# A one-core vision block: attention steps in another order, top-list merge by masks, and the last normalisation in two groups of tiles

### What is the reference?

```python
h = patchify(x) @ W.T + b                      # 784 tokens of 192 features (16 images of 49 tokens)
h = layernorm(h + attention(h))                # 12 heads of 16, causal within an image, decayed sums
scores = sigmoid(h @ gate_weight.T)            # 16 experts
topk_score, topk_ids = top_k(scores.T, 98)     # each expert picks its 98 tokens
xg  = h[topk_ids]
out = einsum(silu(xg @ Wg) * (xg @ Wu), Wd) * topk_score[..., None]
y   = zeros.at[topk_ids].add(out)              # scatter-add over the 16 experts
out = layernorm(h + y + (silu(h @ Ws_g.T) * (h @ Ws_u.T)) @ Ws_d.T)
```

### What was edited?

Attention: on TensorE `turn_o` moves behind `turn_h1` and `turn_qk` in each step of the loop; on VectorE the mask goes ahead of `normalise_o`, and `sum_squares(3)` moves ahead of `variance_o(0)`; on ScalarE the copy of the turned queries and keys goes ahead of a square root, the copies of two small PSUM results of the second half of the tiles move there from VectorE, and GpSimd clips the norms one step earlier.

Merge: the values are turned, copied and reversed while the last token numbers are still being looked up. Two masks say which half won each place. The turned token numbers are multiplied by the masks, and two matmuls that accumulate in PSUM (one with the identity, one with the reversal) give the row. The down products of the fourth shared tile are cut in three parts, which stand between these matmuls.

Tail: tiles 0 to 3 and 4 to 6 are read back, added, measured, normalised and stored as two groups. ScalarE normalises the first group and one tile of the second, VectorE two tiles; the epsilon is added by the square root's bias. Two waits on input loads are also put together into one.

```diff
 YT = 112
 NY = TOKENS // YT
-NY_DVE = 4
...
 
             for k, (to, rows) in enumerate(((y, y_even), (y_2, y_odd))):
                 sp.wait_ge(y_add[k], 16 * (E // 2 - 1))
-                sp.dma_start(to[:, :, :], rows.rearrange("(p t) d -> p t d", t=NY)).then_inc(y_in[k], 16)
+                for g, part in enumerate(GROUPS):
+                    sp.dma_start(to[:, part, :], rows.rearrange("(p t) d -> p t d", t=NY)[:, part, :]).then_inc(y_in[k][g], 16)
...
-            for part, done in ((slice(0, NY_DVE), y_norm), (slice(NY_DVE, NY), y_norm_act)):
-                sp.wait_ge(done, part.stop - part.start)
-                sp.dma_start(out_rows[:, part, :], y_n[:, part, :]).then_inc(y_out, 16)
+            sp.wait_ge(y_norm_act, GROUPS[0].stop)
+            sp.dma_start(out_rows[:, GROUPS[0], :], y_n[:, GROUPS[0], :]).then_inc(y_out, 16)
+            sp.wait_ge(y_norm, NY - GROUPS[1].start - 1)
+            sp.wait_ge(y_norm_act, GROUPS[0].stop + 1)
+            sp.dma_start(out_rows[:, GROUPS[1], :], y_n[:, GROUPS[1], :]).then_inc(y_out, 16)
...
+                shared_down_part(j, 0, FSK)
+
+            def shared_down_part(j, f0, f1):
+                for f in range(f0, f1):
                     last = pe.matmul(bank[BASE_BANKS[j]][0:TT, 0:D], hsT[:, f, j * TT:(j + 1) * TT], wsd_sb[:, f, :],
                                      start=(f == 0), stop=(f == FSK - 1))
-                last.then_inc(shared_y, 1)
+                if f1 == FSK:
+                    last.then_inc(shared_y, 1)
...
                 attend(i - 1)
-                turn_o(i - 2)
                 turn_h1(i - 4)
                 turn_qk(i + 1)
+                turn_o(i - 2)
                 project_o(i - 3)
...
-            for j in range(NH):
-                shared_down(j)
-
-            def by_rank(at, tops):
+            def by_rank(b, tops):
                 flat = lambda ap: ap.rearrange("p a b -> p (a b)")
                 both = ident[0:64, 0:64].rearrange("p (a b) -> p a b", a=2)[:, :, 0:E]
                 for k in range(2):
                     rows = slice(64 + 32 * k, 96 + 32 * k)
-                    pe.matmul(bank[3][32 * k:32 * k + 32, at:at + 2 * E], flat(tops[rows, 0:CALLS, :]), ident[rows, rows],
+                    pe.matmul(bank[b][32 * k:32 * k + 32, 0:2 * E], flat(tops[rows, 0:CALLS, :]), ident[rows, rows],
                               start=True, stop=True)
...
+                pe.matmul(bank[b][64:96, 0:2 * E], flat(tops[0:64, 0:CALLS, :]), both, start=True, stop=True)
+                return pe.matmul(bank[b][96:CAP, 0:2 * E], tops[0:64, CALLS, 0:CAP - 96], both, start=True, stop=True)
+
+            for j in range(NH - 1):
+                shared_down(j)
             pe.wait_ge(top_vals, 2)
-            by_rank(0, top_val)
+            by_rank(3, top_val).then_inc(val_psum, 1)
+            pe.wait_ge(base_ready, NH - 2)
+            shared_down_part(NH - 1, 0, 1)
+            pe.wait_ge(valT_ready, 1)
+            pe.matmul(bank[2][0:CAP, 0:2 * E], rev, val_T[:, :, :], start=True, stop=True).then_inc(rev_psum, 1)
+            shared_down_part(NH - 1, 1, 2)
             pe.wait_ge(top_ready, 1)
-            by_rank(2 * E, top_row).then_inc(top_psum, 1)
-
-            pe.wait_ge(topT_ready, 1)
-            pe.matmul(bank[2][0:CAP, 0:2 * E], rev, top_T[:, 1:4:2, :], start=True, stop=True).then_inc(rev_psum, 1)
+            pe.wait_ge(up_s_ready, 2 * FSK - 1)
+            by_rank(4, top_row).then_inc(top_psum, 1)
+            shared_down_part(NH - 1, 2, FSK)
+            pe.wait_ge(won_ready, 1)
+            pe.matmul(bank[3][0:CAP, 0:E], ident[0:CAP, 0:CAP], won_row[:, 0, :], start=True, stop=False)
+            pe.matmul(bank[3][0:CAP, 0:E], rev, won_row[:, 1, :], start=False, stop=True).then_inc(row_psum, 1)
             for j in range(NT // 2, NT):
                 shared_down(j)
-            keep_busy(2, 5)
+            keep_busy(1, 5)
...
             exp_s(1)
             act.activation(o_var[:, SMALL - 1, 0:1], eps, ACT.Sqrt)
             square_o(0)
+            copy_qkT(3)
             root_o(0)
-            copy_qkT(3)
+            root_norm(1)
+            copy_es_last()
             square_o(1)
             copy_oT(0)
             root_o(1)
-            root_norm(1)
             copy_qkT(4)
+            copy_cum_last()
             copy_oT(1)
             square_o(2)
             for i in range(4, NT - 1):
                 root_r(i - 4)
                 root_o(i - 2)
                 normalise_r(i - 4)
-                copy_oT(i - 2)
                 copy_h1T(i - 4)
                 copy_qkT(i + 1)
+                copy_oT(i - 2)
...
+            act.wait_ge(val_psum, 1)
+            act.copy(val_T[:, :, :].rearrange("p a b -> p (a b)"), bank[3][0:CAP, 0:2 * E]).then_inc(valT_ready, 1)
             copy_base(3)
-            act.wait_ge(top_psum, 1)
-            act.copy(top_T[:, :, :].rearrange("p a b -> p (a b)"), bank[3][0:CAP, 0:4 * E]).then_inc(topT_ready, 1)
             act.wait_ge(pick_ready, 1)
-            act.activation(score[:, :], pick[:, 0, :], ACT.Sigmoid).then_inc(score_ready, 1)
+            act.activation(score[:, :], best[:, :], ACT.Sigmoid).then_inc(score_ready, 1)
 
...
-            act.wait_ge(y_var, 1)
-            act.activation(std2[:, 1, :], std2[:, 0, :], ACT.Sqrt).then_inc(y_std, 1)
+
+            def root_y(g):
+                act.wait_ge(y_var, g + 1)
+                act.activation(std2[:, 0, GROUPS[g]], mv2[:, GROUPS[g], 1], ACT.Sqrt, bias=cst[0:YT, C_EPS:C_EPS + 1])\
+                    .then_inc(y_std, 1)
+
+            def normalise_y(t):
+                act.activation(y_n[:, t, :], y[:, t, :], ACT.Identity, bias=std2[:, 2, t:t + 1],
+                               scale=std2[:, 1, t:t + 1]).then_inc(y_norm_act, 1)
+
+            root_y(0)
             act.wait_ge(y_rstd, 1)
-            for t in range(NY_DVE, NY):
-                act.activation(y_n[:, t, :], y[:, t, :], ACT.Identity, bias=std2[:, 3, t:t + 1],
-                               scale=std2[:, 2, t:t + 1]).then_inc(y_norm_act, 1)
+            for t in range(GROUPS[0].stop):
+                normalise_y(t)
+            root_y(1)
+            act.wait_ge(y_rstd, 2)
+            normalise_y(GROUPS[1].start)
...
             for j in range(NT - 2):
-                if j == 2:
+                if j == 1:
                     clip_norm(1)
...
-            pool.wait_ge(y_in[0], 16)
-            pool.wait_ge(y_in[1], 16)
-            for t in range(NY):
-                pool.tensor_tensor(y[:, t, :], y[:, t, :], y_2[:, t, :], ALU.add).then_inc(y_pair, 1)
+            for g, part in enumerate(GROUPS):
+                pool.wait_ge(y_in[0][g], 16)
+                pool.wait_ge(y_in[1][g], 16)
+                for t in range(part.start, part.stop):
+                    pool.tensor_tensor(y[:, t, :], y[:, t, :], y_2[:, t, :], ALU.add).then_inc(y_pair, 1)
...
             mask(2)
+            sum_squares(3)
             variance_o(0)
             combine(1)
             normalise_o(0)
             mask(3)
-            copy_es(1)
-            sum_squares(3)
             variance_o(1)
             combine(2)
             normalise_o(1)
             invert_norm(1)
-            copy_cum(1)
             variance_r(0)
             variance_o(2)
             for i in range(4, NT - 1):
                 scale_r(i - 4)
+                mask(i)
                 normalise_o(i - 2)
-                mask(i)
                 combine(i - 1)
...
             dve.wait_ge(rev_psum, 1)
-            va, ia = top_T[:, 0, :], top_T[:, 2, :]
-            vb, ib = bank[2][0:CAP, 0:E], bank[2][0:CAP, E:2 * E]
-            dve.tensor_tensor(pick[:, 0, :], va, vb, ALU.max).then_inc(pick_ready, 1)
-            dve.tensor_tensor(pick[:, 1, :], va, vb, ALU.is_ge)
-            link(dve.tensor_tensor(pick[:, 2, :], ia, ib, ALU.subtract))
-            link(dve.tensor_tensor(pick[:, 3, :], pick[:, 2, :], pick[:, 1, :], ALU.mult))
-            link(dve.tensor_tensor(pick[:, 4, :], pick[:, 3, :], ib, ALU.add))
-            dve.tensor_copy(row_i[:, :], pick[:, 4, :]).then_inc(row_ready, 1)
+            dve.tensor_tensor(won[:, 0, :], val_T[:, 0, :], bank[2][0:CAP, E:2 * E], ALU.is_ge)
+            link(dve.tensor_tensor(won[:, 1, :], val_T[:, 1, :], bank[2][0:CAP, 0:E], ALU.is_gt))
+            dve.wait_ge(top_psum, 1)
+            dve.tensor_tensor(won_row[:, :, :].rearrange("p a b -> p (a b)"), bank[4][0:CAP, 0:2 * E],
+                              won[:, :, :].rearrange("p a b -> p (a b)"), ALU.mult).then_inc(won_ready, 1)
+            dve.tensor_tensor(best[:, :], val_T[:, 0, :], bank[2][0:CAP, E:2 * E], ALU.max).then_inc(pick_ready, 1)
+            dve.wait_ge(row_psum, 1)
+            dve.tensor_copy(row_i[:, :], bank[3][0:CAP, 0:E]).then_inc(row_ready, 1)
+            link(dve.tensor_copy(row_f[:, :], bank[3][0:CAP, 0:E]))
...
-            for t in range(NY + 1):
-                if t < NY:
-                    dve.wait_ge(y_pair, t + 1)
```

(123 more changed lines are left out.)

2 lines of the change are left out of this document (removed).

### What did one profiled run look like?

How to read it: one execution, slowest core, us unless ns; L and a number is a source line. 1 busy time by engine, 2 the same in 40 slices (tenths; PEclk the granted TensorE clock), 3 DMA queues, 4 the chain that set the end, 5 groups by cost and what they waited for, 6 DMA issues and landing times.

```text
span 223.6 us, 5027 instructions
## 1 busy us (share of the span) xinstructions
PE 206.3 (92%) x1942; PEld 173.5 (78%) x1942; DVE 143.1 (64%) x340; ACT 97.9 (44%) x219; POOL 93.6 (42%) x113
## 2 busy tenths in 40 slices
PE   7999999978989999999999999999999999999920
PEld 3545554867879986558879999999999999999820
DVE  5353587989977983999535473837374647466482
ACT  2022464453444467334535545536362626364402
POOL 9011333966944200333287774423324242424060
PEclk9999999999999999999999999999999999999995
DMA  6999999100111112210146999999999991104403
GB/s 195 402 311 396 412 413 376 41 4 3 34 34 31 34 48 82 83 28 18 57 121 220 335 341 320 399 304 342 290 317 319 331 337 21 11 7 121 121 0 108
DMA packets 16661, 41.19 MB, mean 184 GB/s; under 512 B 3527, under 2 KB 8252, under 8 KB 16638
## 3 DMA queue, kind: packets, MB, share of 16 engines
q1 hardware_dynamic: 13932, 38.20, 48.2%
q0 software_dynamic: 2560, 2.66, 6.5%
q10 hardware_dynamic: 146, 0.01, 0.0%
HBM read 36.59 MB, written 3.66 MB: 180 GB/s over the span
## 4 chain that ended last, share of the span: by engine, by line
PE 79%; DVE 8%; DMA 5%; ACT 3%; issue 2%; POOL 0%; POOLq 0%; ACTq 0%; SPq 0%; DVEq 0%
PE banks L752 19%; PE banks L744 10%; PE banks L764 9%; PE banks L587 7%; PE banks L448 5%; PE banks L528 5%; PE banks L405 4%; PE banks L605 4%; PE banks L436 3%; PE banks L557 2%; PE banks L416 2%; DMA y_odd_rows<-o_exp,row_i 2%; DVE pT L1265 2%; DMA y<-y_odd_rows 2%; PE banks L511 2%
## 5 line engine op out<-in xcount | busy, mean ns | idle before, releaser
L752 PE MATMUL banks<-xT,w_sb 128*128 128x98 f32 x384 | 46.3, 277 | 0.0
L752 PEld LDWEIGHTS banks<-xT,w_sb 128*128 128x128 f32 x384 | 44.2, 192 | 0.9
L1437 DVE TENSOR_TENSOR hidT<-silu_g,banks 128x490 f32<-128x490 f32 (+2 forms) x32 | 13.5, 458 | 28.4 <-ACT silu_g L1002 28.4
L1002 ACT ACTIVATE silu_g<-banks 128x490 f32<-128x490 f32 (+2 forms) x32 | 12.6, 415 | 40.9 <-PE banks L752 40.9
L1442 DVE TENSOR_TENSOR wd_lo<-w_sb,wd_hi 128x1152 fp32r<-128x1152 f32 x16 | 21.7, 1358 | 6.5 <-ACT wd_hi L1008 6.1
L1148 POOL DMA_INDIRECT y_odd_rows<-o_exp,row_i x7 | 16.6, 2374 | 18.3 <-DVE o_exp L1455 17.9
L744 PE MATMUL banks<-xT,w_sb 64*128 64x98 f32 x384 | 23.6, 275 | 0.5 <-ACT xT L993 0.5
L744 PEld LDWEIGHTS banks<-xT,w_sb 64*128 64x128 f32 x384 | 22.2, 188 | 1.5 <-issue 0.7
L1148 POOL DMA_INDIRECT y_even_rows<-o_exp,row_i x7 | 11.0, 1578 | 27.8 <-DVE o_exp L1455 22.6
L1138 POOL DMA_INDIRECT xg<-h_rows,row_i x16 | 18.2, 1138 | 9.7 <-DVE row_i L1417 5.1
L1008 ACT CAST wd_hi<-w_sb 128x1152 fp32r<-128x1152 f32 x16 | 18.4, 1149 | 4.4 <-PE banks L764 4.4
(11 more groups left out here) (188 smaller groups left out, 377.8 us busy)
## 6 DMA issues: line engine op xcount, KB each, us to landing
w_sb<-w_exp SPq DMA_DIRECT2D x16, 1728.0 KB, 9.5
x_sb<-x SPq DMA_DIRECT2D x6, 392.0 KB, 6.1
wproj_sb<-w_proj SPq DMA_DIRECT2D x2, 396.0 KB, 6.3
h_rows<-h SPq DMA_DIRECT2D x8, 73.5 KB
y_even_rows<-h SPq DMA_DIRECT2D x8, 73.5 KB
y_odd_rows<-y_base SPq DMA_DIRECT2D x2, 294.0 KB
y<-y_even_rows SPq DMA_DIRECT2D x1, 588.0 KB, 4.0
y<-y_odd_rows SPq DMA_DIRECT2D x1, 588.0 KB, 4.0
```

Of the source, the lines that this page charges most:

```text
L752: last = pe.matmul(gate_at(e, f, up), w_sb[:, e % WRING, w0:w0 + 128], xT[:, e % 2, 0:CAP], start=False, stop=(close and f == f1 - 1))
L1437: dve.tensor_tensor(hidT[:, hidden(e, h)], silu_g[:, hidden(e, h)], group_at(e, h, 1), ALU.mult)\
```

### What were the times without the change?

| | before |
|---|---|
| median of 3 runs | 226.13 us (225.78 to 226.35) |
| profiled execution | 225.45 us, span 223.6 us |
| granted TensorE clock | 0.985 of full speed over the span |
| busy: TensorE matmul / weight load | 206.3 us (92%) / 173.5 us (78%) |
| busy: VectorE / ScalarE / GpSimd | 143.1 us (64%) / 97.9 us (44%) / 93.6 us (42%) |
| chain that ended last | TensorE 79%, VectorE 8%, DMA 5%, ScalarE 3%, issue 2% |

### What did the forecast say?

The prediction took latency between engines, not TensorE's work, to bound the three changed places. Savings of 0.8 us in attention, 0.5 us in the merge and 0.4 us in the tail sum to 1.7 us: 224.4 us, range 223.2 to 225.8 us.

### Faster or slower?

Change in run time: -0.64%.

The kernel after takes 224.28 us (median of 8 runs, 223.24 to 224.64) against 225.69 us for the kernel before in the same series (median of 8, 225.14 to 226.43). The ratio is 0.9936, with a 95% interval of 0.9919 to 0.9953: faster by 1.44 us, 1.06 to 1.83 us. The profiled execution took 224.62 us with a span of 222.8 us, 0.8 us less than before.

What follows compares the result with a forecast made beforehand.

Steps and rivals of the forecast that it cites:

- the attention term: Attention: shorter TensorE waits, 2.95 us in all before, save 0.8 us after part is given back.
- TensorE's wait for the turned queries and keys: Attention, first wait, 0.83 us: ScalarE's copy goes ahead of a square root, taking 0.2 us off.
- the waits for the normalised output and its turned copy: Attention: VectorE loses a long reduction between tiles 2 and 3, so these shrink by about 0.2 us together.
- the wait behind the mask of tile 5: Attention, turn of o, 1.12 us: mask first and turn two steps later leave 0.6 us, so 0.5 us saved.
- let all of it carry through to the experts: Attention to experts: TensorE is the chain from there on, so the 0.8 us carries through.
- Merge, forecast 0.5 us: Last token numbers to gather rows: 2.26 us becomes an estimated 1.75 us, so 0.5 us saved.
- the forecast counted four: Merge: four VectorE steps and a ScalarE copy leave the chain; a multiplication and two small matmuls enter.
- Tail, forecast 0.4 us: Tail: earlier adds, partly offset by statistics between them and ScalarE's tiles, save 0.4 us.
- an earlier start of GpSimd's adds: Tail: a smaller first read lets GpSimd start its seven adds about 0.5 us earlier.
- the second set of statistics and ScalarE's four tiles: Tail: VectorE has two statistics sets between adds, ScalarE four tiles before the second root; 0.4 us saving remains.
- The other side, slower at 227.0 us: Attention and tail: later turn of o and moved copies open waits, ScalarE's tiles delay tail; 227.0 us, slower chance 0.07.

### Why was the prediction right, and which of its steps were mis-sized?

The kernel became faster by 1.44 us (ratio 0.9936, 0.9919 to 0.9953), and the forecast was 1.7 us. The main cause is that three stretches on the way to the end, in which the engines wait for one another, became shorter, and that they add: put in alone, the new attention order shortened attention by 0.58 us, the new merge, with one filler matmul fewer, brought the first expert's turned tile 0.38 us nearer, and the new tail took 0.61 us off the trace's tail. Together in one kernel the same stages were shorter by 0.59, 0.38 and 0.59 us. The 95 us of the experts did not change (95.08 and 95.10 us).

That the sum came so close is in part luck: the attention term was 0.2 us too large, the merge was worth 0.1 us less at the first expert than forecast, and the tail 0.2 us more. The forecast time, 224.4 us, is nearer to the measured 224.28 us than the gain is, because the kernel before took 225.69 us in this series and not the 226.13 us from which the forecast started.

- **Attention, forecast 0.8 us, measured 0.59 us.** The forecast took some 0.2 us off TensorE's wait for the turned queries and keys, 0.2 us off the waits for the normalised output and its turned copy, and 0.5 us off the wait behind the mask of tile 5, and let all of it carry through to the experts. The causes were right, as read from the waits: the copy of the turned queries and keys came earlier (the wait for it fell from 0.83 to 0.66 us), the long reduction went out of the way (wait for the normalised output 0.50 to 0.19 us), and in step 5 of the loop the mask ahead of the normalisation cut 1.12 us to 0.70 us. One of the four waits, for the turned copy of o, stayed at 0.50 us. The step that failed is that all of it would carry on to the experts. At the turn behind the mask of tile 5 the gain was 0.90 us (from the attend of tile 1: 18.78 to 17.88 us), at the last attend only 0.59 us (30.39 to 29.80 us). With the loop in the old order the part ahead of it alone kept 0.39 us, so the loop order is worth 0.2 us, not the 0.5 us that its wait promised.

  What gave 0.3 us back is a circle of small steps over three engines, from one tile's combine on VectorE through GpSimd's two sums, ScalarE's square and VectorE's variance to the next mask and combine. VectorE around the last two masks, in the kernel before:

```profile
67.05 0.37 DVE L1303 BATCH_NORM_STATS2 bn<-banks 98x6 f32<-98x192 f32 x1 [1.36 <-PE banks L558]
...
68.94 1.44 DVE L1265 TENSOR_TENSOR pT<-banks,cst 98x588 f32<-98x588 f32 x2
...
70.49 0.76 DVE L1277 TENSOR_TENSOR mix<-banks,coef 98x576 f32<-98x576 f32 x1
...
73.97 1.43 DVE L1265 TENSOR_TENSOR pT<-banks,cst 98x588 f32<-98x588 f32 x2
```

  And in the kernel after:

```profile
66.89 0.37 DVE L1339 BATCH_NORM_STATS2 bn<-banks 98x6 f32<-98x192 f32 x1 [0.83 <-PE banks L564]
...
67.83 0.35 DVE L1326 TENSOR_REDUCE o_var<-o_sq 98x12 f32<-98x192 f32 x1 [0.35 <-ACT o_sq L865]
...
68.77 1.43 DVE L1301 TENSOR_TENSOR pT<-banks,cst 98x588 f32<-98x588 f32 x2
...
70.13 0.21 DVE L1330 RECIPROCAL o_var<-o_var 98x12 f32<-98x12 f32 x1
...
70.38 0.36 DVE L1333 TENSOR_TENSOR o_n<-o_att,o_var 98x192 f32<-98x192 f32 x1
...
70.65 0.75 DVE L1313 TENSOR_TENSOR mix<-banks,coef 98x576 f32<-98x576 f32 x1
...
73.17 0.35 DVE L1326 TENSOR_REDUCE o_var<-o_sq 98x12 f32<-98x192 f32 x1 [0.35 <-ACT o_sq L865]
...
74.12 1.43 DVE L1301 TENSOR_TENSOR pT<-banks,cst 98x588 f32<-98x588 f32 x2
```

  Before, VectorE waited 1.36 us for TensorE's projection in step 5, and the variance behind it had no wait. After, the projection came earlier, and VectorE waited 0.83 us for it and then 0.35 us for the square.

  ScalarE's square was itself held by GpSimd, in the same timeline of the kernel after:

```profile
72.15 0.59 POOL L1113 TENSOR_TENSOR o_att<-o_sum,mix 98x192 f32<-98x192 f32 x1
...
72.77 0.36 ACT L865 ACTIVATE o_sq<-o_att 98x192 f32<-98x192 f32 x1 [0.71 <-POOL o_att L1113]
```

  The masks stand 5.35 us apart (68.77 and 74.12 us). Before, the last two stood 5.03 us apart (68.94 and 73.97 us), so this step lost 0.32 us, and the last attend waits 0.21 us for VectorE where it had not waited before. All of the loss lies between the mask and the combine behind it, 1.88 us instead of 1.55 us, where the new order has put the normalisation (the lines at 70.13 and 70.38 us). From that combine to the last mask it takes 3.47 us after and took 3.48 us before. The last mask stands behind the loop and is ahead of its normalisation in both kernels. So the new order moves the normalisation to another place of the circle and does not shorten it: it brings the masks of the loop earlier, and the last mask gives that back. That this circle is what limits is read from these waits; it was not shortened by itself. A trial with the old order in the last loop step alone did not separate it from the later turn of o, as it was 0.19 us slower through a wait of its own: the turn has to wait 0.55 us for a mask that then comes late.

- **Merge, forecast 0.5 us, measured 0.51 us at the rows and 0.38 us at the first expert.** The forecast was that the chain from the last token numbers to the rows gets 0.5 us shorter, and counted this as saved. The chain did: through TensorE it takes 1.98 us from the start of the last token numbers to the end of the line that writes the rows, where the old one took 2.49 us. Five VectorE steps left it, where the forecast counted four. That it is all saved is the step that missed. The gather was issued 1.10 us behind the rows in both, but the first turned tile came 4.43 instead of 4.30 us behind them, as it stands on TensorE right behind filler matmuls (`keep_busy`). The change cuts these from two to one (four and two lines of the trace). Before, with the weight load of the turn, which waits for the gathered tile, and the turn:

```profile
111.88 1.48 PE L396 MATMUL banks<-cst 128*98 128x392 f32 x4
...
112.87 0.14 PEld L730 LDWEIGHTS banks<-cst,xg 98*128 98x128 f32 x1 [0.16 <-DMA xg<-h_rows,row_i]
...
113.20 0.33 PE L730 MATMUL banks<-cst,xg 98*128 98x98 f32 x2
```

  After:

```profile
112.31 0.82 PE L402 MATMUL banks<-cst 128*98 128x392 f32 x2
...
112.71 0.41 PEld L744 LDWEIGHTS banks<-cst,xg 98*128 98x128 f32 x2 [0.23 <-DMA xg<-h_rows,row_i]
...
112.97 0.33 PE L744 MATMUL banks<-cst,xg 98*128 98x98 f32 x2
```

  The filler took 1.32 us from its start to the turn and now takes 0.66 us. It starts 0.28 us later behind the first round of the top lists (23.46 and 23.74 us), since the shared products end later. The difference is the 0.38 us. So the first expert follows TensorE's own work here, and earlier rows are of use because less filler is needed. What one filler matmul fewer gives without the new merge was not tried. It can be bounded by an estimate: before, the weight load began at 112.87 us, and in the trace where it came closest to the turn the turn followed 0.12 us behind it (112.32 and 112.44 us), so the turn could have come about 0.2 us earlier, not 0.38 us.

  The gather itself took longer: the weight load of the turn began 4.17 instead of 3.97 us behind the rows. In the kernel after, the store of the first half of the shared block is issued 1.14 us ahead of it (108.50 and 109.64 us) instead of 2.92 us (107.08 and 110.00 us), since its fourth tile ends later, and may still be under way. That this is the reason was not tried.

- **Tail, forecast 0.4 us, measured 0.59 us between the two profiled runs.** Over the four traces with the old tail it took 15.32 to 15.60 us (mean 15.49), over the three with the whole new tail 14.71 to 14.86 us (mean 14.77), so by means it is 0.72 us. The forecast was that an earlier start of GpSimd's adds gives 0.5 us and that the second set of statistics and ScalarE's four tiles take a little of it back. Both steps were there: GpSimd began 0.51 us earlier after the issue of the reads (4.12 to 3.61 us), and the first group's statistics on VectorE took all of that back, as its last add came no earlier against the output of expert 14 (8.07 before, 8.24 us after). What was mis-sized is what is left behind the last add: 7.25 us before, 6.49 us after, since only three tiles remain to be normalised there and ScalarE does one of them (0.55 us) instead of three (1.42 us). With only the reads split and the normalisation as before, the tail took 14.88 us, 0.61 us under the mean of the old ones: the early read by itself gives most of the gain. The two groups of statistics and stores add about 0.1 us to it by the means, which is less than the three traces differ among themselves, and the timed ratios do not show it either (0.9952 with the split reads alone, 0.9960 with the whole new tail). ScalarE's four tiles did hold up the second root, as the forecast feared, in the timeline after:

```profile
216.43 1.86 ACT L1063 ACTIVATE y_n<-y,std 112x192 f32<-112x192 f32 x4 [0.49 <-DVE std L1525]
...
217.23 0.31 DVE L1518 BATCH_NORM_AGGREGATE mv<-bn 112x2 f32<-112x6 f32 x3
218.20 0.28 ACT L1059 ACTIVATE std<-mv,cst 112x3 f32<-112x3 f32 x1
```

  The second group's variances are there at 217.54 us, and the root starts at 218.20 us, so it waits up to 0.66 us for the tiles ahead of it; what another order would give was not tried.

- **The other side, slower at 227.0 us** through new waits in each attention step and a tail held by ScalarE's four tiles, did not come about: attention got new small waits, among them 0.21 us for combine on TensorE and twice 0.35 us for the square on VectorE, and was still 0.59 us shorter.

The two profiled runs differ by only 0.8 us, less than the 1.54 us of their stages, because the run after began attention 0.74 us later. That is not the change's doing: in four trials whose code up to that point was that of the kernel before, the attend of tile 1 began at 46.20, 46.36, 47.16 and 47.93 us, with the input loads. Nor is it the waits on input loads that the change puts in one: they stand ahead of the scores of tile 1, and TensorE waits there 0.40 us for VectorE's mask in both kernels.

### What carries over to other kernels?

Cut two traces at landmarks that both have, and compare the lengths between them: here all stages but the tail repeated to some hundredths of a microsecond while whole runs scattered by more than each part's gain, so 0.38 us could be read where a ratio of 0.9990 with an interval of half a per cent said nothing. A wait that is taken off the busiest engine may be given back by a circle around it, as 0.31 us of 0.90 us was here: before counting 0.5 us, follow the data from one tile's step to the next over all engines, add the steps up, and see whether the new order shortens the circle or only moves a step within it. Where the busiest engine runs filler ahead of a wait, look at the filler too: here the gain of an earlier gather appeared only with less of it. Where a chain begins with a read, try splitting the read first: here it gave most of what the larger rewrite of the tail gave.

### What did the runs show of the hardware?

Cutting the last read from 588 KB to a first part of 336 KB (and a second of 252 KB behind it) brought its landing from 4.0 us to 3.5 us after the issue, and the second part landed 3.7 us after its own. Over all eight traces the 588 KB landed after 4.0 to 4.2 us (mean 4.1) and the 336 KB after 3.4 to 3.6 us (mean 3.5). So 252 KB less saved 0.6 us by the means, and at that rate the 588 KB would be 1.4 of the 4.1 us: an estimate of 2.7 us is spent whatever the size. The Trainium skill, on the page "DMA: Bandwidth & Descriptors" in its section on the anatomy of one DMA, puts the fixed part at about 2.0 us for a DMA on GpSimd's path. The reads here were issued by SP and not by GpSimd, so no run here shows that figure; the estimate for these reads is larger.

The loads at the start scatter more than any stage: the attend of tile 1 began between 46.20 and 48.78 us over the eight traces, while attention behind it, with the old order, took 42.04 to 42.07 us in all four.
